# Segment attention with two units' scores on four tiles of TensorE, and the last values and outputs of a batch in the next batch's slots

### What does this kernel compute?

```python
x = x + _L0_attn_ref(_layernorm(x), ...)      # then cross attention, experts, a second layer

def _L0_attn_ref(seq, g_norm, W_qkv, W_out, pm):
    x = seq * rsqrt(mean(seq * seq, -1) + eps) * g_norm
    q, k, v = split(x @ W_qkv, 3)              # 16 heads of 64
    q = q * cos + rotate_half(q) * sin         # k in the same way
    # fold the 256 tokens into 4 segments of 64; memory pm ahead of k and v
    scores = einsum('bhid,bhjd->bhij', q, k) * 64 ** -0.5      # 64 x (16 + 64)
    scores = where((j < 16) | (j - 16 <= i), scores, -1e30)
    attn = softmax(scores, -1)
    out = einsum('bhij,bhjd->bhid', attn, v)
    return out @ W_out
```

### What does the change do?

The scores of two units, the even and the odd heads of the same pairs, are now one entry `pair` for TensorE: it writes two banks of four, and its products alternate among the four tiles of 64 rows by 64 columns. The mask product, once 128x128 in one piece, becomes one 64x64 piece for each tile. The order in a slot is new: transposition of this unit's probabilities, normalisation of the next unit, the pair (in even slots), the unit's peaks and exponentials, two chunks one after the other, and what is left. The last values product and the outputs of a batch run in slots 0, 1 and 3 of the next batch, and one more round of `body` finishes the last batch; the value products of the next batch run in slots 5 and 7. For the two more score banks, the transposed probabilities keep one bank instead of two, and the output product uses the projection banks.

```diff
-    products = [("chunk", 1, c) for c in range(NCH)] + [("v", 1, n) for n in range(NV)]
     product = ((0, 0), (0, 1), (1, 0))
-    in_slot = (2, 2, 2, 2, 2, 2, 2, 2)
-    body, at = [("ln", 2, 0)], 0
+    body = []
     for u in range(NU):
-        mine, at = products[at:at + in_slot[u]], at + in_slot[u]
+        body.append(("probsT", 0, u))
+        if u in (1, 3, 5, 7):
+            body.append(("heads", 0 if u > 1 else -1, (u - 3) // 2 % NP))
+        body.append(("norm", 0, u + 1) if u + 1 < NU else ("norm", 1, 0))
+        if u % 2 == 0:
+            body.append(("pair", 0, u + 2) if u + 2 < NU else ("pair", 1, u + 2 - NU))
         body.append(("scores", 0, u + 2) if u + 2 < NU else ("scores", 1, u + 2 - NU))
-        if u in (3, 5, 7):
-            body.append(("heads", 0, (u - 3) // 2))
-        body += mine[:1]
-        body.append(("norm", 0, u + 1) if u + 1 < NU else ("norm", 1, 0))
-        body.append(("probsT", 0, u))
-        body += mine[1:]
-        if u == 1:
-            body.append(("xn", 2, 0))
-        if u in (2, 4, 6):
-            body.append(("pv", 0, u // 2 - 1))
-    body += [products[at], products[at + 1], ("pv", 0, 3), ("out", 0, 0), ("heads", 0, 3)] + products[at + 2:] + [("out", 0, 1), ("xT", 2, 0)]
+        body.append(("chunk", 1, 2 * u))
+        body.append(("chunk", 1, 2 * u + 1))
+        if u % 2 == 0:
+            body.append(("pv", 0 if u else -1, (u // 2 - 1) % NP))
+        body += {0: [("ln", 2, 0)], 1: [("out", -1, 0)], 2: [("xn", 2, 0)], 3: [("out", -1, 1)], 4: [("xT", 2, 0)],
+                 5: [("v", 1, 0), ("v", 1, 1)], 7: [("v", 1, 2), ("v", 1, 3)]}.get(u, [])
     first = [("ln", 0, 0), ("xn", 0, 0), ("ln", 1, 0), ("xT", 0, 0), ("xn", 1, 0)] + [("chunk", 0, c) for c in range(NCH // 2)]
-    first += [("scores", 0, 0), ("chunk", 0, 8), ("scores", 0, 1), ("chunk", 0, 9), ("norm", 0, 0)]
+    first += [("pair", 0, 0), ("scores", 0, 0), ("chunk", 0, 8), ("scores", 0, 1), ("chunk", 0, 9), ("norm", 0, 0)]
...
-        for step in range(STEPS):
+        for step in range(STEPS + 1):
             for what, ahead, n in body:
-                if step + ahead < STEPS:
+                if 0 <= step + ahead < STEPS:
                     do(what, n, step + ahead)
     proj_uses = []
-    run(lambda what, n, s: proj_uses.append((what, n, s)) if what in ("chunk", "v", "xT") else None)
+    run(lambda what, n, s: proj_uses.append((what, n, s)) if what in ("chunk", "v", "xT", "out") else None)
...
-        scores = [pb(f"scores{i}", [128, 512]) for i in range(2)]
-        pT = [pb(f"pT{i}", [A_KEYS, 512]) for i in range(2)]
+        scores = [pb(f"scores{i}", [128, 512]) for i in range(4)]
+        pT = pb("pT", [A_KEYS, 512])
         pv = pb("pv", [128, 512])
-        y = pb("y", [128, 512])
-        pT_memory = y[:, 384:512]
+        pT_memory = pv[:, 384:512]
...
-                        act.activation(probsT[:, n % RING, :], pT[n % 2][:], ACT.Copy).then_inc(pT_free, 1)
+                        act.activation(probsT[:, n % RING, :], pT[:], ACT.Copy).then_inc(pT_free, 1)
...
-                        dve.wait_ge(y_full, s * GT + n + 1)
+                        bank, times = proj_filled(what, n, s)
+                        dve.wait_ge(proj_full[bank], times)
                         row = x[:, s * GT + n, :]
-                        dve.tensor_tensor(row, row, y[:, 0:D], ALU.add).then_inc(y_free, 1)
+                        dve.tensor_tensor(row, row, proj[bank][:, 0:D], ALU.add).then_inc(proj_free[bank], 1)
...
-                    elif what == "scores":
-                        g, t, par = units[n]
-                        bank, r = scores[n % 2], 64 * par
+                    elif what == "pair":
+                        g, t, _ = units[n]
+                        banks = [scores[(n + par) % 4] for par in range(2)]
                         pe.wait_ge(term_used, s * NCH + (g + 1) * NCH // 2)
                         if s == 0 and n == 0:
                             pe.wait_ge(memory_ready, 1)
-                        if s * NU + n >= 2:
-                            pe.wait_ge(scores_free, s * NU + n - 1)
-                        mm(bank[:, 0:4 * A_KEYS], ident_b[:], chip["seg_mask_b"][:].rearrange("p i k -> p (i k)"),
-                           start=True, stop=False)
+                        if s * NU + n >= 4:
+                            pe.wait_ge(scores_free, s * NU + n - 2)
+                        mask = chip["seg_mask_b"][:].rearrange("p i k -> p (i k)")
+                        for sg in range(2):
+                            for par in range(2):
+                                rows = slice(64 * par, 64 * par + 64)
+                                mm(banks[par][64 * sg:64 * sg + 64, 0:4 * A_KEYS], ident_b[rows, rows], mask[rows, :],
+                                   start=True, stop=False)
                         for i in range(4):
                             for sg in range(2):
-                                seg = 2 * t + sg
-                                ins = mm(bank[64 * sg:64 * sg + 64, A_KEYS * i:A_KEYS * i + A_KEYS],
-                                         q[r:r + 64, b, 4 * g + i, SEG * seg:SEG * seg + SEG], k[r:r + 64, b, 4 * g + i, seg, :],
-                                         start=False, stop=(i == 3))
-                        ins.then_inc(scores_full, 1)
+                                for par in range(2):
+                                    seg, r = 2 * t + sg, 64 * par
+                                    ins = mm(banks[par][64 * sg:64 * sg + 64, A_KEYS * i:A_KEYS * i + A_KEYS],
+                                             q[r:r + 64, b, 4 * g + i, SEG * seg:SEG * seg + SEG], k[r:r + 64, b, 4 * g + i, seg, :],
+                                             start=False, stop=(i == 3))
+                        ins.then_inc(scores_full, 2)
                     elif what == "probsT":
-                        if s * NU + n >= 2:
-                            pe.wait_ge(pT_free, s * NU + n - 1)
+                        if s * NU + n >= 1:
+                            pe.wait_ge(pT_free, s * NU + n)
                         pe.wait_ge(probs_ready, s * NU + n + 1)
                         for i in range(4):
-                            ins = nc.tensor.transpose(pT[n % 2][:, 128 * i:128 * i + 128], probs[:, n % RING, i, :], ident)
+                            ins = nc.tensor.transpose(pT[:, 128 * i:128 * i + 128], probs[:, n % RING, i, :], ident)
                         ins.then_inc(pT_full, 1)
...
-                        if s * GT + n >= 1:
-                            pe.wait_ge(y_free, s * GT + n)
+                        bank, times = proj_filled(what, n, s)
+                        proj_wait(what, n, s)
                         for c in range(A_CHUNKS):
-                            ins = mm(y[:, 0:D], oT[:, n, c, :], w_out[:, c, :], start=(c == 0), stop=(c == A_CHUNKS - 1))
-                        ins.then_inc(y_full, 1)
+                            ins = mm(proj[bank][:, 0:D], oT[:, n, c, :], w_out[:, c, :], start=(c == 0), stop=(c == A_CHUNKS - 1))
+                        ins.then_inc(proj_full[bank], 1)
```

More of the change, by code:

```diff
@@ L534, in segment_attention @@
         keys_filled = sem("keys_filled")
-        y_full, y_free = sem("y_full"), sem("y_free")
         dve_chain = sem("dve_chain")
@@ L619, in do @@
                         for i in range(4):
-                            ins = act.activation(probs[:, r, i, :], scores[n % 2][:, A_KEYS * i:A_KEYS * i + A_KEYS], ACT.Exp,
+                            ins = act.activation(probs[:, r, i, :], scores[n % 4][:, A_KEYS * i:A_KEYS * i + A_KEYS], ACT.Exp,
                                                  bias=neg_peak[:, r, i:i + 1], accum_out=sums[:, r, i, :])
@@ L700, in do @@
                         dve.wait_ge(scores_full, s * NU + n + 1)
-                        dve.reduce_max(neg_peak[:, n % RING, :], scores[n % 2][:, 0:4 * A_KEYS].rearrange("p (h k) -> p h k", h=4),
+                        dve.reduce_max(neg_peak[:, n % RING, :], scores[n % 4][:, 0:4 * A_KEYS].rearrange("p (h k) -> p h k", h=4),
                                        AX.X, negate=True).then_inc(peak_ready, 1)
```

### Where does the old version spend its time?

The page is one execution under the profiler, slowest core; times in us unless marked ns, Lnnn a source line. Parts: engine busy times, 40 slices in busy tenths (PEclk is TensorE's granted clock), DMA queues, the critical chain, the costliest instruction groups (busy, mean ns, idle before and its releaser), DMA issues. The chain is left out here.

```text
span 1260.1 us, 24901 instructions
## 1 busy us (share of the span) xinstructions
PE 982.2 (78%) x9377; PEld 625.4 (50%) x9377; DVE 791.6 (63%) x2011; ACT 677.7 (54%) x1435; POOL 411.2 (33%) x515
## 2 busy tenths in 40 slices
PE   3599999998468888988999994358767778892784
PEld 3477777786333433455767773114334334441343
DVE  6677777763266676447777765345657567547666
ACT  3256666666125564668788783235655546461221
POOL 0577777777232230033222124121222223101000
PEclk8589999999668998989999996657989889895976
DMA  6300000000132421111000000633333242200001
GB/s 197 36 2 2 2 2 2 2 2 2 26 52 44 70 36 18 36 34 34 1 1 1 1 1 8 66 46 44 50 44 56 43 55 44 36 4 0 1 0 33
DMA packets 53041, 35.70 MB, mean 28 GB/s; under 512 B 12680, under 2 KB 49725, under 8 KB 52925
## 3 DMA queue, kind: packets, MB, share of 16 engines
q1 hardware_dynamic: 50812, 32.59, 15.8%
q10 hardware_dynamic: 2112, 1.55, 0.4%
HBM read 11.51 MB, written 1.05 MB: 10 GB/s over the span
## 5 line engine op out<-in xcount | busy, mean ns | idle before, releaser
L1420 DVE TENSOR_REDUCE self_peak<-self_scores 128x4 f32<-128x1024 f32 (+1 forms) x96 | 116.6, 1222 | 96.2 <-PE self_scores L1471 96.2
L1262 ACT ACTIVATE self_probs<-self_scores 128x1024 f32<-128x1024 f32 x96 | 98.2, 1023 | 97.2 <-PE self_scores L1471 95.3
L620 ACT ACTIVATE seg_probs<-seg_scores,seg_neg_peak 128x80 f32<-128x80 f32 x256 | 80.2, 326 | 76.5 <-DVE seg_neg_peak L701 75.8
L1918 DVE TENSOR_TENSOR moe_h_low<-moe_h,moe_h_high 128x512 fp32r<-128x512 f32 x128 | 87.0, 687 | 54.8 <-ACT moe_h_high L1841 54.4
L565 POOL TENSOR_TENSOR seg_swapped<-seg_swapped,table 128x256 f32<-128x256 f32 x128 | 100.6, 786 | 17.0 <-DVE seg_swapped L698 17.0
L1420 DVE TENSOR_REDUCE cross_peak<-cross_scores 128x4 f32<-128x1024 f32 x64 | 77.9, 1223 | 38.6 <-PE cross_scores L1471 37.8
L1832 ACT ACTIVATE moe_h<-moe_h,b 128x512 f32<-128x512 f32 x128 | 84.4, 659 | 24.7 <-PE moe_h L1971 20.8
L1262 ACT ACTIVATE cross_probs<-cross_scores 128x1024 f32<-128x1024 f32 x64 | 65.3, 1022 | 47.2 <-PE cross_scores L1471 46.7
L1807 POOL TENSOR_TENSOR moe_acc<-moe_scaled,moe_acc 128x512 f32<-128x512 f32 x28 | 36.2, 1293 | 134.5 <-DVE moe_scaled L1930 134.5
L1841 ACT ACTIVATE moe_h_high<-moe_h 128x512 fp32r<-128x512 f32 x128 | 76.5, 598 | 4.1
L1624 PE MATMUL self_pv<-self_probs,values 128*32 128x128 f32 (+1 forms) x1024 | 66.9, 359 | 1.1 <-ACT self_o_cols L1266 1.1
(11 more groups left out here) (459 smaller groups left out, 2771.0 us busy)
## 6 DMA issues: line engine op xcount, KB each, us to landing
stack<-cross_part SPq DMA_DIRECT2D x96, 64.0 KB
self_raw<-self_part SPq DMA_DIRECT2D x96, 64.0 KB
stack<-self_part SPq DMA_DIRECT2D x96, 64.0 KB
moe_raw<-in_L_ffn_W SPq DMA_DIRECT2D x16, 256.0 KB, 3.8
stack<-in_L_attn_W_qkv SPq DMA_DIRECT2D x6, 256.0 KB, 4.8
self_v_raw<-self_vT SPq DMA_DIRECT2D x16, 64.0 KB
out<-x SPq DMA_DIRECT2D x1, 1024.0 KB, 5.1
self_y_raw<-self_oT_own SPq DMA_DIRECT2D x32, 24.0 KB
```

The costliest lines, as they stand in the source:

```text
L620: ins = act.activation(probs[:, r, i, :], scores[n % 2][:, A_KEYS * i:A_KEYS * i + A_KEYS], ACT.Exp, bias=neg_peak[:, r, i:i + 1], accum_o ...
L1262: act.activation(probs[:, u % RING, :], pairs[pair_of["exp", g, n]][:], ACT.Exp, scale=w["scale"])\
L1420: dve.reduce_max(to, heads, AX.X).then_inc(max_free, 1)
L1918: dve.tensor_tensor(h_part[1][:, S % RING, :], h_ps[S % RING][:], h_part[0][:, S % RING, :], ALU.subtract)\
```

### How fast was the old version?

| quantity | value |
|---|---|
| time, median of 3 executions | 1267.03 us (1261.97 to 1268.4) |
| profiled execution: its time, its span | 1261.95 us, 1260.1 us |
| TensorE, VectorE, ScalarE, GpSimd busy, whole span | 78%, 63%, 54%, 33% |
| VectorE on a chunk: cosine product, shuffle (mean of 128 each) | 414 ns, 442 ns |
| ScalarE: one exponential of 80 columns (mean of 256), copy of a unit's transposed probabilities | 326 ns, 596 ns |
| output additions, one for 128 tokens: first, last | 101.7 us, 321.4 us |

### What did the forecast say?

TensorE was taken to bound the segment stage; about 3.0 us net a batch over seven full batches gives 21 us, the last perhaps 2 more: 1267 - 23 = 1244 us, range 1229 to 1263 us.

### Faster or slower?

Change in run time: +0.7%.

| | before | changed |
|---|---|---|
| median time | 1266.59 us (20 runs) | 1273.56 us (20 runs) |
| ratio to before, 95% interval | | 1.007 (1.0043 to 1.0097) |
| last output addition of the segment stage | 321.4 us | 325.4 us |
| one batch in the steady stretch | 31.81 us | 34.49 us |

The kernel became 0.7% slower by the ratio in the table (the two medians alone are 0.55% apart); 1244 us had been forecast. The batch is taken from the mask product of the same pair in successive batches (97.86 to 270.32 us for five; before, 104.85 to 263.88). In the two profiled executions the segment stage ends 4.0 us later.

What follows compares the result with a forecast made beforehand.

Steps and rivals of the forecast that it cites:

- Two units' scores on four tiles: Segment-stage scores on TensorE: mask products 0.15 us instead of 0.48 a pair, records 0.8 to 1.1 instead of 1.40; about 3 us saved a batch.
- Sharing the projection banks: Outputs and values behind two adjacent chunks: about 0.5 us new waiting in four slots of eight, 2 us less what hides.
- The sum: Segment-stage batch: savings against new waiting, net about 3.0 us off 31.81, a new period near 28.8 us.
- 0.85 us of idle time: TensorE's idle part of one 31.81 us segment-stage batch before the change, taken from its busy share between 180 and 220 us.
- VectorE's 0.86 us on a chunk: Segment stage: time VectorE needs to empty a chunk from the projection banks, 0.41 and 0.44 us in the table.
- The last values and outputs in slots: Segment stage: moving the last values and outputs into slots removes most of TensorE's 0.85 us idle a batch.
- The way to a slower kernel that the prediction named: Segment stage: scores do not overlap, shared banks cost 1 us or more in four slots; 1280 us, chance of slower 0.07.

### Why was the prediction wrong?

The main cause: the output products lost their own bank of PSUM and were put straight behind the two chunks whose banks they now take. TensorE, which had set the pace with 97% of its time busy, stood still 1.8 us ahead of each output product until VectorE had emptied a chunk. With the output products in the bank of the probabilities-times-values product, and order and arithmetic as they were, a batch took 30.51 us instead of 34.49 and the kernel 1255.17 us instead of 1273.56, which turns 0.7% slower than before into 0.7% faster. The 1244 us forecast are not reached in this way: of 200 us the value products still waited 11.6 us for chunks, and the output products 8.4 us for their input.

- **Two units' scores on four tiles were to cost TensorE about 3 us less a batch.** The mechanism held and the size was larger. A pair takes 0.81 us instead of 1.88, 4.3 us less for four pairs: its mask products take 0.16 us (0.15 expected) and its scores 0.65 (0.8 to 1.1 expected). With the pairs taken apart again in the new order the kernel took 1292.19 us, so they give 19 us there. The Trainium skill, "TensorEngine Tiling (Array Packing)", Key Properties, says that different tiles can run their weight loads and matmuls in parallel; the trace agrees, with 32 records in 0.65 us (202.37 to 203.02) where 16 took 0.70.
- **Sharing the projection banks was to add about 0.5 us of waiting in four slots of eight, 2 us a batch less what hides.** This is the step that failed. The waits were 1.8 us at each output product and 1.0 us at each pair of value products, 5.6 us a batch for two and two. The sum also took most of its 2 us as hidden and gave no reason: 3 us for the pairs and 0.85 us of idle time, less 2, is 1.85, and it went on with 3.0. Nothing hid: TensorE's idle time rose from 1.1 to 6.1 us a batch.
- **Why it was sized too small.** The prediction priced only VectorE's 0.86 us on a chunk, as if VectorE began when the chunk is ready. That price was about right; the time until VectorE begins was missing. VectorE works in the order of its list, and normalisation and peaks stand ahead of the chunks: in one round of the trace a chunk complete at 206.28 us was taken up at 207.50 and released at 208.27, and the output product started at 208.42. Then VectorE waited 1.52 us for the output product, before the next normalisation. The two engines took turns. Putting the chunks ahead of normalisation and peaks on VectorE was no way out: with that order the kernel took 1317.18 us, since VectorE then stood 64.1 us of 200 waiting for chunks, and the exponentials behind it waited too.
- **The last values and outputs in slots were to remove most of the 0.85 us of idle time.** That did not come. The old place of the outputs had no idle time to speak of: with a bank of their own, the output products waited 0.5 us in the whole stage. The idle time stood at the value products (3.7 us of 200) and at the transposed input (2.0 us). The new order with its lent banks, but without pairs, takes 37.60 us a batch and 2.2% more time than before.
- **The clock was not in the sum.** TensorE had a granted clock of 1.00 in the steady stretch before and 0.95 after. With the outputs behind the probabilities-times-values products instead, the clock was 1.00 and the same products took 26.6 us of busy time a batch instead of 28.4: the slower clock cost some 1.8 us a batch. The output products alone account for 1.4 of it, with 325 ns a record instead of 280 and 32 records a batch.
- **The sum, as measured.** 31.8 us, less 4.3 for the pairs, plus 5.0 of idle time and 1.8 for the slower clock, gives 34.3 of the 34.5 us measured. Over five steady batches the change is +13.4 us. The first batch has no earlier outputs in its slots and was 5.3 us shorter (28.8 instead of 34.1 us); its second pair came 1.65 us earlier (69.10 instead of 70.75 us), and what follows the five batches took 2.4 us less. The stage therefore ended 4.0 us later in the trace. The medians differ by 7.0 us, with an interval of about 5.4 to 12.3 us; how much of the 3 us between is the self attention's own spread stays open.
- **The way to a slower kernel that the prediction named (1280 us, chance of slower 0.07).** It named the shared banks with 1 us or more of waiting in four slots, and that came on average. It tied this to scores that do not overlap on four tiles, and that did not come: the waits alone, with the clock, were enough.

How the pairs' gain is lost in the old order is settled only in part. There the kernel with pairs took 1268.48 us and without 1269.79, against 1264.85 and 1265.82 before; TensorE's waits at the one bank of transposed probabilities rose from 4.2 to 9.1 us in 200 with pairs, and those of chunk products for a bank from 1.8 to 6.1, but no run gave the transposed probabilities their second bank back, since four score banks leave no room.

The Trainium skill, "TensorEngine Tiling (Array Packing)", section "Gotcha 1: PSUM Pressure", says that different row tiles write to different PSUM banks. The changed kernel does so, with the even and the odd heads of a pair in two banks; two pairs at a time take four. The Trainium skill, "TensorEngine Tiling (Array Packing)", section "PSUM Bottleneck", says that after a 4x TensorE speedup the copy out of PSUM may become the bottleneck. Here the scores became 2.3 times as fast (1.88 to 0.81 us), and TensorE's idle share of the steady stretch went from 3.3% to 17.6%; but VectorE was busy only 145.88 of those 200 us, so the waits come from the order of the work rather than from a full VectorE.

### What carries over to other kernels?

When a faster product needs more PSUM banks, list which results lose their own bank, and for each one the instruction that must finish before the next product there may start. Price that wait from the moment at which the emptying engine reaches the result in its own order, not from the length of the emptying alone. A bank that happens to be free at that place of the order (here that of the probabilities-times-values product) can be worth more than a better order: it was worth 18.4 us, and moving the output products behind the probabilities-times-values products 8.4 us.

### What was not expected of the hardware?

The normalisation on VectorE (128x320, both operands in SBUF) took 759 ns on average after, 597 ns before, for the same instruction. Of the 48 normalisations of the changed kernel from 100 to 300 us, 36 ended 0.34 to 0.36 us after the GpSimd product that was running when they started; the other twelve took 0.49 us and started with GpSimd idle or in the last 0.1 us of a product. Here is the timeline of the changed kernel, GpSimd and then VectorE, whose second row falls where GpSimd had been idle since 220.01 us:

```profile
206.10 0.73 POOL L564 TENSOR_TENSOR seg_swapped<-seg_swapped,table 128x256 f32<-128x256 f32 x1
...
210.80 0.73 POOL L569 TENSOR_TENSOR seg_k<-seg_term,seg_swapped 128x256 f32<-128x256 f32 x1
```

```profile
210.89 0.98 DVE L707 TENSOR_TENSOR seg_probs<-seg_probs,seg_inv_sum 128x320 f32<-128x320 f32 x1
...
221.02 0.49 DVE L707 TENSOR_TENSOR seg_probs<-seg_probs,seg_inv_sum 128x320 f32<-128x320 f32 x1
```

The normalisation that started at 206.28 us ended at 207.18, and GpSimd's product at 206.83; the one that started at 210.89 ended at 211.87, and GpSimd's product at 211.53. In the kernel before, three that ran while GpSimd was in a memset, whose row names no input, took 0.49 us (at 296.77, 298.27 and 299.97 us). The Trainium skill, "SBUF — State Buffer", section "SBUF: two separate sides", says that a VectorE operation with two SBUF inputs and a GpSimd operation that reads SBUF exclude each other for a whole instruction. The trace agrees with such a wait, but no run isolated it. At 0.16 us for eight units it adds some 1.3 us a batch to the engine that the banks wait for. It is not what made the kernel slower: with the output products in the bank of the probabilities-times-values product the mean was 743 ns, and that kernel was faster than before.
